# A state-space mixer's softplus in one ScalarE function, and the engines' loops written out

### What does this kernel compute?

```python
def _mamba_dir(x, in_w, conv_w, conv_b, xproj_w, dt_w, dt_b, A_log, D, out_w):
    ...
    xi = jax.nn.silu(xc + conv_b[None, :, None]).transpose(0, 2, 1)
    x_dbl = jnp.einsum('bld,ed->ble', xi, xproj_w)
    dt, Bc, Cc = jnp.split(x_dbl, [DT_RANK, DT_RANK + D_STATE], axis=-1)
    delta = jax.nn.softplus(jnp.einsum('blr,dr->bld', dt, dt_w) + dt_b)
    A = -jnp.exp(A_log)
    deltaA = jnp.exp(delta[..., None] * A)
    dBx = delta[..., None] * Bc[:, :, None, :] * xi[..., None]
    ...
        h = dA_t * h + dBx_t
        y = jnp.einsum('bdn,bn->bd', h, C_t)
```

### What was edited?

The softplus is one ScalarE function that reads PSUM, with the bias added in it. Relu, absolute value, exponential, logarithm and two squares on ScalarE, the series, mask and blend on VectorE, and the polynomial and sum on GpSimd go, with their five tiles. The second rank expansion (`dt` with c = 1) goes to the bank `PI[0]`, behind the last copy of the rows, so that it does not wait for the first one to be read. Places in the schedule move by a step or so: the z products from steps 6 and 8 to 8 and 9, the tail of the tile before one step later, `du` from 12 to 11, the z copies from 12 and 14 to 13 and 15. Every `Fori` of every stage becomes a Python loop, so its passes stand one behind the other in the program.

```diff
-        PREP_ACT = {"silu": 7, "x40": 8, "mid": 9, "softplus0": 9, "lo": 10, "softplus1": 10, "exp": 10,
-                    "log": 11, "squares": 11, "z": 12, "zs": 14}
-        PREP_DVE = {"series": 9, "blend": 11}
-        PREP_POOL = {"poly": 9, "delta": 11, "du": 12}
+        PREP_ACT = {"silu": 7, "x40": 8, "mid": 9, "lo": 10, "softplus": 10, "z": 13, "zs": 15}
+        PREP_POOL = {"du": 11}
...
-            with eng.Fori(2, TILES - 1) as T:
+            for T in range(2, TILES - 1):
...
-            def poly(v):
-
-                pool.wait_ge(s["series_ready"], v + 1)
-                nc.gpsimd.tensor_tensor(pp[:, :, :], eu[:, :, :], sq[:, :, :], ALU.subtract
-                                        ).then_inc(s["poly_done"], 1)
-
-            def delta(v, d):
-                pool.wait_ge(s["log1p_done"], v + 1)
-                nc.gpsimd.tensor_tensor(dl[d][:, :, :], dl[d][:, :, :], lw[:, :, :], ALU.add
-                                        ).then_inc(s["delta_ready"], 1)
...
             def dt(v, d, c):
                 if c == 1:
-                    pe.wait_ge(s["softplus_in"], CH * v + 1)
-                nc.tensor.matmul(PI[1][:, :], dtw[:, d, c * P:(c + 1) * P], x40[:, :],
+                    pe.wait_ge(s["rows_ready"], v + 1)
+                nc.tensor.matmul(PI[1 - c][:, :], dtw[:, d, c * P:(c + 1) * P], x40[:, :],
                                  start=True, stop=True).then_inc(s["dt_done"], 1)
...
-                nc.scalar.activation(dl[d][:, c, :], PI[1][:, :], ACT.Relu, bias=bias)
-                nc.scalar.activation(lw[:, c, :], PI[1][:, :], ACT.Abs, bias=bias).then_inc(s["softplus_in"], 1)
-
-            def exp(v):
-                act.wait_ge(s["softplus_in"], CH * (v + 1))
-                nc.scalar.activation(eu[:, :, :], lw[:, :, :], ACT.Exp, scale=-1.0).then_inc(s["exp_u"], 1)
-
-            def log(v):
-                act.wait_ge(s["exp_u"], v + 1)
-                nc.scalar.activation(lw[:, :, :], eu[:, :, :], ACT.Ln, bias=1.0).then_inc(s["ln_a"], 1)
-
-            def squares(v):
-                nc.scalar.activation(pp[:, :, :], eu[:, :, :], ACT.Square, bias=third[:, :], scale=0.5)
-                nc.scalar.activation(sq[:, :, :], eu[:, :, :], ACT.Square).then_inc(s["squares_ready"], 1)
+                for c in range(CH):
+                    act.wait_ge(s["dt_done"], CH * v + c + 1)
+                    nc.scalar.activation(dl[d][:, c, :], PI[1 - c][:, :], ACT.Softplus, bias=mcol[:, d, c, 1:2]
+                                         ).then_inc(s["softplus_done"], 1)
...
-            def series(v):
-
-                dve.wait_ge(s["squares_ready"], v + 1)
-                nc.vector.scalar_tensor_tensor(out=sq[:, :, :], in0=pp[:, :, :], scalar=7.0 / 18, in1=sq[:, :, :],
-                                               op0=ALU.add, op1=ALU.mult).then_inc(s["series_ready"], 1)
-                nc.vector.tensor_scalar(small[:, :, :], eu[:, :, :], SMALL, None, ALU.is_lt
-                                        ).then_inc(s["mask_done"], 1)
-
-            def blend(v):
-                dve.wait_ge(s["ln_a"], v + 1)
-                dve.wait_ge(s["mask_done"], v + 1)
-                dve.wait_ge(s["poly_done"], v + 1)
-                apart(dve)
-                nc.vector.copy_predicated(lw[:, :, :], small[:, :, :], pp[:, :, :]).then_inc(s["log1p_done"], 1)
```

More of the change, by code:

```diff
@@ L147, in _ @@
             load(1, 1)
-            with sp.Fori(1, LAYERS // 2) as lp:
+            for lp in range(1, LAYERS // 2):
                 for i in range(2):
@@ L208, in _ @@
             layer(0, False)
-            with pool.Fori(1, LAYERS - 1) as l:
+            for l in range(1, LAYERS - 1):
                 layer(l, False)
@@ L294, in _ @@
             layer(1, 1, False)
-            with pe.Fori(1, LAYERS // 2) as lp:
+            for lp in range(1, LAYERS // 2):
                 for par in range(2):
@@ L427, in _ @@
             layer(0, True)
-            with act.Fori(1, LAYERS - 1) as l:
+            for l in range(1, LAYERS - 1):
                 layer(l, False)
@@ L517, in _ @@
             layer(0, True)
-            with dve.Fori(1, LAYERS) as l:
+            for l in range(1, LAYERS):
                 layer(l, False)
@@ L595, in mixer_stage @@
     CG = 4
-    SMALL = 1.0 / 64
     with ExitStack() as ctx:
@@ L617, in mixer_stage @@
         rows = [m.sb(f"rows{d}", [3 * BC, TOK], BF16) for d in range(2)]
[L618 to L622, removed]
         dl = [m.sb(f"dl{d}", [P, CH, TOK]) for d in range(2)]
@@ L638, in mixer_stage @@
         mhalf = m.sb("mmhalf", [P, SUB])
-        third = m.sb("m_third", [P, 1])
         dbx = [m.ps(f"dbx{i}", [P, CH, TOK]) for i in range(2)]
@@ L645, in mixer_stage @@
                  "conv_done silu_done z_kept zs_ready xproj_done x40_ready hi_ready mid_ready hi_taken mid_taken rows_ready "
-                 "dt_done exp_u softplus_in squares_ready mask_done series_ready poly_done log1p_done "
-                 "delta_ready du_ready c_stored c_loaded0 c_loaded1 "
+                 "dt_done softplus_done "
+                 "du_ready c_stored c_loaded0 c_loaded1 "
                  "bcast_done dA_ready dbx_ready state_ready hc_ready y_step yb_ready xk_ready "
                  "out_done bn_done moments_ready var_eps_ready rstd_ready applied "
-                 "gain_chain x_turned x_stored ln_a").split()
+                 "gain_chain x_turned x_stored").split()
         s = {n: m.sem("m_" + n) for n in names}
         block = ctx.enter_context(nc.Block())
-        TAIL = {"stats1": 10, "root1": 10, "apply1": 12, "gain": 13, "stats2": 2, "root2": 2,
+        TAIL = {"stats1": 11, "root1": 11, "apply1": 13, "gain": 14, "stats2": 2, "root2": 2,
                 "apply2": 4, "store": 11, "keep": 2, "gate": 1}
-        PREP_ACT = {"silu": 7, "x40": 8, "mid": 9, "softplus0": 9, "lo": 10, "softplus1": 10, "exp": 10,
-                    "log": 11, "squares": 11, "z": 12, "zs": 14}
-        PREP_DVE = {"series": 9, "blend": 11}
-        PREP_POOL = {"poly": 9, "delta": 11, "du": 12}
+        PREP_ACT = {"silu": 7, "x40": 8, "mid": 9, "lo": 10, "softplus": 10, "z": 13, "zs": 15}
+        PREP_POOL = {"du": 11}
         def drive(eng, prologue, unit, epilogue):
@@ L736, in _ @@
             nc.gpsimd.memset(eps[:, :], 1e-5)
-            nc.gpsimd.memset(third[:, :], -1.0 / 3)
             nc.gpsimd.memset(blank[:, :], 0.0)
@@ L748, in _ @@
             ins.then_inc(s["taps_ready"], 1)
-            def poly(v):
-                pool.wait_ge(s["series_ready"], v + 1)
-                nc.gpsimd.tensor_tensor(pp[:, :, :], eu[:, :, :], sq[:, :, :], ALU.subtract
-                                        ).then_inc(s["poly_done"], 1)
-            def delta(v, d):
-                pool.wait_ge(s["log1p_done"], v + 1)
-                nc.gpsimd.tensor_tensor(dl[d][:, :, :], dl[d][:, :, :], lw[:, :, :], ALU.add
-                                        ).then_inc(s["delta_ready"], 1)
             def scaled(v, d):
-                pool.wait_ge(s["delta_ready"], v + 1)
+                pool.wait_ge(s["softplus_done"], CH * (v + 1))
                 if not isinstance(v, int) or v >= 2:
@@ L794, in prologue @@
             def prologue():
-                poly(0)
-                delta(0, 0)
                 scaled(0, 0)
@@ L810, in unit @@
                     if has_next:
[L811 to L814, removed]
                         if n == PREP_POOL["du"]:
@@ L872, in dt @@
                 if c == 1:
-                    pe.wait_ge(s["softplus_in"], CH * v + 1)
-                nc.tensor.matmul(PI[1][:, :], dtw[:, d, c * P:(c + 1) * P], x40[:, :],
+                    pe.wait_ge(s["rows_ready"], v + 1)
+                nc.tensor.matmul(PI[1 - c][:, :], dtw[:, d, c * P:(c + 1) * P], x40[:, :],
                                  start=True, stop=True).then_inc(s["dt_done"], 1)
             def z(v, d, T, c):
-                pe.wait_ge(s["z_kept"] if c == 1 else s["rows_ready"], v + 1)
+                pe.wait_ge(s["z_kept"] if c == 1 else s["softplus_done"], v + 1 if c == 1 else CH * (v + 1))
                 nc.tensor.matmul(PI[0][:, :], inw[:, d, (CH + c) * P:(CH + c + 1) * P],
@@ L906, in tail_base @@
                 else:
-                    pe.wait_ge(s["softplus_in"], CH * (2 * T + 4))
+                    pe.wait_ge(s["softplus_done"], CH * (2 * T + 4))
                 pe.wait_ge(s["xk_ready"], T + 1)
@@ L928, in tail_back @@
                 if not last:
-                    pe.wait_ge(s["softplus_in"], CH * (2 * T + 5))
+                    pe.wait_ge(s["softplus_done"], CH * (2 * T + 5))
                 for j in range(SUB):
@@ L951, in unit @@
                 T_next = T + d
-                free1 = [("softplus_in", CH * (u + 1))]
+                free1 = [("softplus_done", CH * (u + 1))]
                 if d == 1 and has_prev:
@@ L981, in unit @@
                             take(u + 1, 1 - d, 1)
+                        if n == 5:
```

(60 more changed lines are left out.)

### What does the profiler show before the change?

One profiled execution on the slowest core, in us unless ns is written; L12 is line 12 of the kernel. 1 busy time (PEld: TensorE's weight loads), 2 busy tenths in 40 slices (PEclk: granted clock), 3 DMA queues, 4 the chain that ended last, 5 costly groups with the idle time before them and its releaser, 6 DMA issues. The chain is left out here.

```text
span 3565.9 us, 42895 instructions
## 1 busy us (share of the span) xinstructions
PE 3093.5 (87%) x11767; PEld 1842.2 (52%) x11767; DVE 2419.8 (68%) x4127; ACT 1795.1 (50%) x3135; POOL 1809.1 (51%) x1418
## 2 busy tenths in 40 slices
PE   8788888368988888888769999799999779999999
PEld 3344444223333333333346666477777557777777
DVE  1488888649999999999923422456566476666665
ACT  0255555166665665656425544355555434544454
POOL 0488888247777777776730100123223235555555
PEclk9999999679999999999979999899999889999999
DMA  1000000011111111111111321333433220000000
GB/s 30 0 5 9 5 9 0 24 53 71 60 72 60 71 59 71 60 62 69 60 49 38 82 48 24 99 119 130 141 108 128 68 57 4 4 4 4 4 4 7
DMA packets 69514, 175.51 MB, mean 49 GB/s; under 512 B 5673, under 2 KB 43434, under 8 KB 56706
## 3 DMA queue, kind: packets, MB, share of 16 engines
q1 hardware_dynamic: 69378, 173.84, 14.9%
HBM read 137.51 MB, written 36.31 MB: 49 GB/s over the span
## 5 line engine op out<-in xcount | busy, mean ns | idle before, releaser
L774 POOL TENSOR_TENSOR hc<-hs,Cs 128x1024 f32<-128x1024 f32 x256 | 603.2, 2360 | 235.7 <-DVE hs L1190 228.1
L1190 DVE TENSOR_TENSOR_SCAN hs<-dA,dbx 128x1024 f32<-128x1024 f32 x256 | 584.2, 2282 | 19.3 <-DVE dbx L1184 2.9
L2310 POOL TENSOR_TENSOR x_hl<-x_hf,x_hh 128x512 fp32r<-128x512 f32 x272 | 351.7, 1293 | 357.5 <-ACT x_hh L2449 356.9
L1087 ACT ACTIVATE dA<-dl,negA 128x510 f32<-128x510 f32 x512 | 340.7, 714 | 374.8 <-DVE hs L1190 315.8
L895 PE MATMUL PY<-hc,ident 128*128 128x512 f32 x1024 | 510.2, 622 | 13.6 <-POOL hc L774 13.5
L2557 DVE TENSOR_TENSOR x_hx<-x_s,xP 128x512 f32<-128x512 f32 x256 | 175.7, 686 | 219.9 <-PE xP L2370 168.5
L1184 DVE TENSOR_TENSOR dbx<-du,dbx 128x1024 f32<-128x1024 f32 x256 | 309.0, 1207 | 12.0 <-PE dbx L887 7.0
L2442 ACT ACTIVATE x_s<-xP 128x512 f32<-128x512 f32 x272 | 162.7, 598 | 292.6 <-PE xP L2361 291.9
L895 PEld LDWEIGHTS PY<-hc,ident 128*128 128x128 f32 x1024 | 200.4, 197 | 192.2 <-issue 139.4
L887 PE MATMUL dbx<-rows,pick 96*128 96x512 bf16 x512 | 160.8, 397 | 138.1 <-DVE hs L1190 137.7
L1837 POOL TENSOR_TENSOR th2s<-th,ri 128x256 f32<-128x256 f32 x128 | 79.2, 618 | 387.0 <-DVE ri L2138 385.1
(11 more groups left out here) (307 smaller groups left out, 7138.3 us busy)
## 6 DMA issues: line engine op xcount, KB each, us to landing
Cs<-state_outputs SPq DMA_DIRECT2D x64, 1024.0 KB, 4.7
head_dots<-dots SPq DMA_DIRECT2D x32, 1024.0 KB, 4.4
by_head<-head_dots SPq DMA_DIRECT2D x32, 1024.0 KB, 4.8
wb<-token_weights SPq DMA_DIRECT2D x8, 2048.0 KB, 13.8
x_raw<-in_x_w SPq DMA_DIRECT2D x24, 272.0 KB, 2.9
w<-in_tok_w SPq DMA_DIRECT2D x16, 192.0 KB, 2.5
wb<-in_e_w SPq DMA_DIRECT2D x1, 2048.0 KB, 8.0
e_w<-in_e_w SPq DMA_DIRECT2D x1, 2048.0 KB, 12.4
```

Source lines behind the costliest of these rows:

```text
L774: nc.gpsimd.tensor_tensor(hc[n % NHC][:, :, :], hs[n % NHS][:, :, :], Cs[k % 2][:, n % CG:n % CG + 1, :].to_broadcast([P, CH, TOK]), ALU.m ...
L1087: ins = nc.scalar.activation(dst[:, :, lo:lo + L - 1], src[:, :, lo:lo + L - 1], ACT.Exp, scale=negA[:, d, c, n:n + 1])
L1190: nc.vector.tensor_tensor_scan(order(d, hs[n % NHS][:, :, :]), order(d, dA[d][n % NDA][:, :, :]), order(d, dbx[n % 2][:, :, :]), 0.0, ALU. ...
L2310: nc.gpsimd.tensor_tensor(hl[c % 2][:, :], hf[c % 2][:, :], hh[c % 2][:, :], ALU.subtract).then_inc(s["hidden_split"], 1)
```

### How fast was the old version?

| what | before |
|---|---|
| median time, us (range) | 3534.96 (3534.22 to 3535.0) |
| profiled execution, its own time, us | 3567.69 |
| span of the profiled execution, us | 3565.9 |
| instructions | 42895 |
| PE busy, us (share) | 3093.5 (87%) |
| DVE busy, us (share) | 2419.8 (68%) |
| ACT busy, us (share) | 1795.1 (50%) |
| POOL busy, us (share) | 1809.1 (51%) |
| DMA queues of kind instruction, MB | 1.11 and 0.56 |

### What was expected?

VectorE was taken to set the mixer's pace, busy 193.8 of 200 us. The mixer gives 75 - 11 + 8 = 72 us and the loops 10: 3535 - 82 = 3453, say 3452 us, range 3415 to 3485.

### Did it help?

New time over old: 0.9749, so faster.

| | before | after |
|---|---|---|
| median time, us (lowest to highest, runs) | 3534.98 (3534.22 to 3564.8, 4) | 3447.9 (3434.38 to 3468.0, 4) |
| span of the profiled execution, us | 3565.9 | 3455.6 |
| first to last scan of the mixer, us | 1025.3 | 946.7 |
| weight product to first scan, us | 43.7 | 33.4 |

The ratio is 0.9749, 95% interval 0.9704 to 0.9794: faster, by 87 us between the medians. The profiled pair is 110.3 us apart; why it shows more is read in the start of the token stage, further down.

What follows compares the result with a forecast made beforehand.

Steps and rivals of the forecast that it cites:

- What carries the gain: Mixer loop: series, mask and blend leave VectorE, 5.5 us a direction 1 unit, 4.5 in direction 0, 75 us gross.
- What TensorE would give back: Mixer loop: TensorE at 93% busy and VectorE's waits for expansions return 1.5 us a tile, 11 us.
- The preparation ahead of the loop: Ahead of the mixer's loop: without logarithm, squares, series, blend and sum the first scan comes 8 us earlier.
- The loops: Written-out loops in all stages: no arithmetic changes, loop ends in layers, attention and last stage give 10 us.
- The feared starving of the engines: Large loops: 4.1 us queue wait in each of about 23 written-out iterations, 94 us lost, 3557 us; slower at 0.05.
- The sum: Whole kernel: the mixer's 72 us and the loops' 10 us, 3535 - 82 = 3453, say 3452 us.

### Why was the prediction right, and where one term was off?

**What carries the gain: right.** The prediction said that VectorE sets the pace in the mixer and that its series, mask and blend are what the time is made of, 5.5 us in a unit (one direction of one tile of tokens) of direction 1 and 4.5 in direction 0, 75 us for 15 units. This is the main cause of the measured 87 us. With those three instructions issued again on VectorE, in the changed kernel and on tiles that nothing else reads, the stretch from the first to the last scan went from 946.7 back to 1021.8 us, 75.1 of the 78.6 us it had lost. With the removed work of ScalarE and GpSimd put back in the same manner the stretch was 950.2 us, 3.5 longer: what these engines lost was off the path. The exponential, logarithm and squares on ScalarE and the polynomial and sum on GpSimd carry almost nothing of the gain in the loop.

**What TensorE would give back: wrong, the term of 11 us.** The prediction took 1.5 us a tile back, since TensorE would go to 93% busy (it went from 172.1 to 181.1 us in 200, 91%) and VectorE already waited for an expansion, the product in which TensorE spreads a row of B for it. The measured give-back is nothing: VectorE's waits for expansions in the loop fell from 7.0 to 0.2 us. The step that failed is that it weighed the busy share and the one wait, and passed over the parts of the diff that moved TensorE's work: the z products (for the gate) and the tail of the tile before came one or two steps later, and the second rank expansion (the product that the second half of the softplus reads) went to another PSUM bank than the first. With these undone in the changed kernel the give-back is there. With the z products and the tail at their old steps the stretch was 963.8 us in place of 946.7, with the second bank alone taken away 954.1, with both 979.7, and VectorE waited 15.9, 6.6 and 30.7 us.

The last of these kernels kept 45.6 of the 78.6 us (1025.3 - 979.7). What the function would bring in the whole old schedule stays open. In the kernels with one bank the softplus of the first half stands at ScalarE's step 10 behind a table load of 1.28 us, where the kernel before read that bank at step 9 with no load ahead, and TensorE waited 13.3 us for it in the loop (second bank alone taken away), against 0.8 in the kernel before.

**The preparation ahead of the loop: right, 8 us foretold.** From the weight product at the mixer's entry to the first scan it was 43.7 us before and 33.4 after, 10.3 less; with only the loops written out it was 42.1, so about 1.6 of this is not the softplus.

**The loops: right in size, 10 us foretold, and not sure to be there.** Written out alone they gave 3523.7 against 3533.8 us, ratio 0.9979 with an interval of 0.9951 to 1.0008. By stages the traces have 1.7 us less in the scans' stretch and 4.1 behind it. The feared starving of the engines did not come: the instruction queues fetched 2.46 MB after the change in place of 1.67, and GpSimd's wait for its queue at the entry of the stage behind the mixer was 4.1 us and is 4.0.

**The sum.** Foretold were 82 us, 3452 in place of 3535; measured are 3447.9. By stages the profiled pair has 78.6 in the scans' stretch, 10.3 ahead of it, 5.1 behind it and 16.3 in the token stage. Of the last, 12 to 15 us are put down to TensorE's rate at the start: two executions of the written-out token code in which TensorE stayed at its slow rate as long as in the kernel before reached the mixer at 712.4 and 715.6 us, and the changed one, sooner at full rate, at 700.7. Without it the change is worth 95 to 99 us. That the medians are only 87 us apart, and 3452 so close to 3447.9, is then in part luck: the steps add up to about 15 us more than foretold, 11 of them the give-back that did not come. The timed runs agree: the lowest before and after are 99.8 us apart and the highest 96.8. Which of them began at which rate is not on record.

### What carries over to other kernels?

Where one engine paces a loop, price a change by that engine's removed instructions, from start to start in the timeline, and let the work of the others count for nothing until a wait names it. When the pace quickens, the next engine's place in the order matters more than its busy share: with TensorE busy for 91, 88, 90 and 86% of 200 us VectorE waited 0.2, 6.6, 15.9 and 30.7 us for it, by where its side work stood and whether its expansions shared a bank. And before two medians are compared, look whether their executions began alike; a stage's own stretch told 7 us apart where the medians could not.

### What did the runs show of the hardware?

TensorE can stay at half its rate for long at the start of an execution. In eight profiled executions, of eight kernels that begin with the same eight embeddings of 14 matmuls, an embedding took 12.15 us at first and 6.18 at full rate. The change came near 55 us of the span in three, near 97 and 113 us in two, and in three not before the embeddings had ended, at about 122 us. The kernel before is one of these three, though its TensorE was busy 50.00 of the 50 us from 50 to 100. The recorded clock was 1.00 there. The Trainium skill, "TensorE: Matmul & The Clock Gate", section "Seeing it yourself", warns that the recorded clock events were seen to be unreliable; these traces agree, as the durations of equal matmuls tell the level and the record does not. What decides the moment stays open: no run here isolates it.

The series (SCALAR_TENSOR_TENSOR) and the blend (COPY_PREDICATED) read two SBUF tensors each on VectorE. Ahead of the loop, with GpSimd idle, they took 1.23 and 1.29 us for 128x1024. In the loop the series took 2.49 us in some units and 1.53 in others, and the trace before shows that it waited for the multiplication that GpSimd was at (in order of time, direction 1 and then direction 0):

```profile
1247.95 2.36 POOL L774 TENSOR_TENSOR hc<-hs,Cs 128x1024 f32<-128x1024 f32 x1 [0.99 <-DVE hs L1190]
1248.90 2.49 DVE L1163 SCALAR_TENSOR_TENSOR m_sq<-pp,m_sq 128x1024 f32<-128x1024 f32 x1
...
1310.24 2.35 POOL L774 TENSOR_TENSOR hc<-hs,Cs 128x1024 f32<-128x1024 f32 x1 [1.00 <-DVE hs L1190]
1312.15 1.53 DVE L1163 SCALAR_TENSOR_TENSOR m_sq<-pp,m_sq 128x1024 f32<-128x1024 f32 x1
```

The series ends 1.08 and 1.09 us after GpSimd's instruction, whenever it began. In all 15 units of the loop it is 1.07 to 1.09 us, and 1.14 to 1.18 for the blend; with both put back alone it is 1.08 to 1.09 and 1.16 to 1.19. So this is no slower rate but a wait of VectorE, which the profile counts as busy time. The mask, with one tensor read, took 0.68 us beside GpSimd's polynomial (at 1313.60) and 0.68 with GpSimd idle (in the kernel with VectorE's work put back). The Trainium skill, "GPSIMD Engine Reference", in its Specifications, names contention over the SBUF interfaces that the two engines share, for VectorE's instructions with two SBUF inputs; the trace agrees, with the 1.26 us by which 2.49 exceeds 1.23. In the kernel before, the 16 series and 16 blends were busy 31.7 + 39.7 us, and by an estimate from these durations 31 us of that was such waiting: 71.4 - 16 x (1.23 + 1.29). It left with the two instructions, while taking GpSimd's polynomial away alone did not make them cheaper: put back alone, the series took 2.49 us on average.
